# A conditioned attention block: projections three steps ahead of the scores, eight V buffers, new orders within a step

### What does this kernel compute?

```
x: (128, 32, 256) f32, cond: (128, 256)
scale, shift = split(cond @ W_ada.T + b_ada)
h = layernorm(x) * (1 + scale) + shift
q = h @ Wq.T (16 heads of 16);  c = h @ Wkd.T;  k, v = c @ Wku.T, c @ Wvu.T (4 heads of 16)
q, k = rope(q), rope(k)
attn = softmax(q k^T / 4)          # no mask takes effect at 32 tokens
out = x + (attn v) @ Wo.T
```

### What was edited?

The projection runs three units ahead of the scores in place of two; K's rope follows at three and its turn at two, where they were at two and one; Q's rope stays at two and its turn at one; statistics go one unit further ahead. The scale of h (`mod`) runs five units ahead in place of four, its shift still four. V gets eight buffers. VectorE, GpSimd, ScalarE and TensorE get other orders within a step, and what preceded step 0 in steps -6 to -1 is now written out call by call on each engine. The instructions of a stage stay as they were.

```diff
-V_BUFFERS = 4
+V_BUFFERS = 8
-STATS, RSTD, NORM, XT, MOD, ROUND, QKV, TURN, SCORES, HEADS, OUT, RES = 11, 7, 6, 5, 4, 3, 2, 1, 0, -1, -2, -3
+MEAN, VARIANCE, RSTD, NORM, XT, MOD, SHIFT, ROUND = 12, 11, 7, 6, 5, 5, 4, 4
+QKV, K_ROPE, K_TURN, Q_ROPE, Q_TURN, SCORES, HEADS, OUT, RES = 3, 3, 2, 2, 1, 0, -1, -2, -3
...
 GpSimd
-                groups(rstd, turn, i, RSTD_BEFORE, RSTD, QUAD)
-                at(k_rope, turn, i, QKV)
-                at(shift, turn, i, MOD)
-                at(q_rope, turn, i, QKV)
-                at(h_low, turn, i, MOD)
+                at(shift, turn, i, SHIFT)
+                if (i + RSTD) % QUAD == 0 and (not isinstance(turn, int) or i + RSTD < UNITS):
+                    rstd(turn * BODY + (i + RSTD), (i + RSTD) % BODY, QUAD)
+                at(q_rope, turn, i, Q_ROPE)
+                at(h_low, turn, i, ROUND)
+                at(k_rope, turn, i, K_ROPE)
+            rstd(0, 0, 1)
+            rstd(1, 1, 1)
+            shift(0, 0)
+            h_low(0, 0)
+            shift(1, 1)
+            rstd(2, 2, 2)
+            k_rope(0, 0)
+            h_low(1, 1)
...
 VectorE
                 at(residual, turn, i, RES)
-                at(k_turn, turn, i, TURN)
+                at(q_turn, turn, i, Q_TURN)
                 at(row_max, turn, i, SCORES)
                 at(subtract_max, turn, i, SCORES)
-                at(q_turn, turn, i, TURN)
-                at(mod, turn, i, MOD)
+                at(k_turn, turn, i, K_TURN)
                 at(inverse, turn, i, HEADS)
                 at(divide, turn, i, HEADS)
                 at(y_turn, turn, i, HEADS)
+                at(mod, turn, i, MOD)
...
 ScalarE (before: mean_ready, variance_ready, norm_ready, then:)
-                at(h_high, turn, i, ROUND)
-                at(mean, turn, i, STATS)
-                at(norm, turn, i, NORM)
-                at(variance, turn, i, STATS - 1)
-                at(qk_out, turn, i, QKV)
-                at(v_blocks, turn, i, QKV)
-                at(exps, turn, i, SCORES)
+                at(variance, turn, i, VARIANCE)
+                at(norm, turn, i, NORM)
+                at(qk_out, turn, i, QKV)
+                at(h_high, turn, i, ROUND)
+                at(exps, turn, i, SCORES)
+                at(v_blocks, turn, i, QKV)
+                at(mean, turn, i, MEAN)
+            mean(0, 0)
+            variance(0, 0)
+            mean(1, 1)
+            variance(1, 1)
+            norm(0, 0)
+            w_kv_out()
+            w_qkv_high()
+            shift_out()
+            norm(1, 1)
...
+            for u in range(8, VARIANCE):
+                mean(u, u)
+                variance(u, u)
+            norm(5, 5)
+            mean(VARIANCE, VARIANCE)
...
 TensorE
                 at(scores, turn, i, SCORES)
                 at(heads_out, turn, i, HEADS)
                 at(qkv, turn, i, QKV)
+                at(project, turn, i, OUT)
                 at(diff_t, turn, i, SCORES)
-                at(project, turn, i, OUT)
                 at(xhat_t, turn, i, XT)
+            xhat_t(0, 0)
+            xhat_t(1, 1)
+            qkv(0, 0)
+            qkv(1, 1)
+            xhat_t(2, 2)
+            xhat_t(3, 3)
+            qkv(2, 2)
+            xhat_t(4, 4)
```

More of the change, by code:

```diff
@@ L36 @@
 ROOT_D = 16.0
-STATS, RSTD, NORM, XT, MOD, ROUND, QKV, TURN, SCORES, HEADS, OUT, RES = 11, 7, 6, 5, 4, 3, 2, 1, 0, -1, -2, -3
+MEAN, VARIANCE, RSTD, NORM, XT, MOD, SHIFT, ROUND = 12, 11, 7, 6, 5, 5, 4, 4
+QKV, K_ROPE, K_TURN, Q_ROPE, Q_TURN, SCORES, HEADS, OUT, RES = 3, 3, 2, 2, 1, 0, -1, -2, -3
 BODY = 8
-FIRST, LAST = -NORM, UNITS - RES
+LAST = UNITS - RES
 FIRST_FULL = 5
-LAST_FULL = FIRST_FULL + (UNITS - STATS - FIRST_FULL) // BODY * BODY
-STATS_BEFORE = {-6: (0, 1), -5: (1, 2), -4: (2, 4), -3: (4, 6), -2: (6, 8), -1: (8, 10), 0: (10, 11)}
-RSTD_BEFORE = {-6: (0, 1), -5: (1, 2), -4: (2, 4), -3: (4, 6), -1: (6, 8)}
+LAST_FULL = FIRST_FULL + (UNITS - MEAN - FIRST_FULL) // BODY * BODY
 WARM = 9
@@ L181, in steps @@
         def steps(eng, step):
-            for i in range(FIRST, FIRST_FULL):
+            for i in range(FIRST_FULL):
                 step(0, i)
@@ L193, in at @@
                 stage(turn * BODY + (i + ahead), (i + ahead) % BODY)
[L195 to L202, removed]
         block = ctx.enter_context(nc.Block())
@@ L326, in step @@
             def step(turn, i):
-                groups(rstd, turn, i, RSTD_BEFORE, RSTD, QUAD)
-                at(k_rope, turn, i, QKV)
-                at(shift, turn, i, MOD)
-                at(q_rope, turn, i, QKV)
-                at(h_low, turn, i, MOD)
+                at(shift, turn, i, SHIFT)
[12 more added lines that the diff above has]
+            h_low(1, 1)
+            shift(2, 2)
+            q_rope(0, 0)
+            h_low(2, 2)
+            rstd(4, 4, 2)
+            k_rope(1, 1)
+            shift(3, 3)
+            q_rope(1, 1)
+            h_low(3, 3)
+            k_rope(2, 2)
+            rstd(6, 6, 2)
             steps(pool, step)
@@ L422, in step @@
                 at(residual, turn, i, RES)
-                at(k_turn, turn, i, TURN)
+                at(q_turn, turn, i, Q_TURN)
                 at(row_max, turn, i, SCORES)
                 at(subtract_max, turn, i, SCORES)
-                at(q_turn, turn, i, TURN)
-                if isinstance(turn, int) and i == -MOD:
-                    scale()
-                at(mod, turn, i, MOD)
-                if isinstance(turn, int) and i == -MOD:
-                    w_qkv_low()
+                at(k_turn, turn, i, K_TURN)
                 at(inverse, turn, i, HEADS)
@@ L434, in step @@
                 at(y_turn, turn, i, HEADS)
+                at(mod, turn, i, MOD)
+            scale()
+            mod(0, 0)
+            w_qkv_low()
+            mod(1, 1)
+            k_turn(0, 0)
+            mod(2, 2)
+            mod(3, 3)
+            q_turn(0, 0)
+            k_turn(1, 1)
+            mod(4, 4)
             steps(dve, step)
@@ L441, in _, with w_kv_out, w_qkv_high, shift_out @@
             act.dma_start(const_in_sb[:], consts).then_inc(const_in, 16)
[L442 to L457, removed]
+            def w_kv_out():
+                act.wait_ge(kv_done, 1)
+                act.activation(w_qkv_sb[:, :, DQ:], pt_ps[:, 0:KT * 2 * GD].rearrange("p (k n) -> p k n", k=KT),
+                               ACT.Copy).then_inc(w_ready, 1)
+            def w_qkv_high():
+                act.wait_ge(w_q_in, 16)
+                act.wait_ge(w_ready, 1)
+                act.activation(w_hi_sb[:], w_qkv_sb[:], ACT.Copy).then_inc(w_hi_done, 1)
+            def shift_out():
+                act.wait_ge(const_in, 16)
+                act.wait_ge(ada_done, 2)
+                for k in range(KT):
+                    act.activation(shift_sb[:, k], y_ps[:, k * P:(k + 1) * P], ACT.Identity,
+                                   bias=b_ada_sb[:, KT + k:KT + k + 1]).then_inc(shift_ready, 1)
+            def mean(u, n):
+                p, at_n = n % LOADS, n % STAT_BUFFERS
                 if later(u, STAT_BUFFERS):
                     act.wait_ge(rstd_done, u - STAT_BUFFERS + 1)
[L461 to L467, removed]
+                if later(u, 1):
+                    act.wait_ge(mean_done, u)
+                act.wait_ge(x_in[p], (16 // LOADS) * (u - p) + 16)
+                act.wait_ge(const_ready, 3)
                 act.activation(unused_sb[:, 0], x_sb[:, bass.ds(u, 1), :].rearrange("p u d -> p (u d)"), ACT.Copy,
@@ L472, in variance @@
                 at_n = n % STAT_BUFFERS
+                if later(u, 1):
+                    act.wait_ge(stats_done, u)
+                act.wait_ge(mean_done, u + 1)
+                act.wait_ge(const_ready, 3)
                 act.activation(unused_sb[:, 1], x_sb[:, bass.ds(u, 1), :].rearrange("p u d -> p (u d)"), ACT.Square,
@@ L475, in variance, with norm @@
                                accum_out=var_sb[:, at_n:at_n + 1]).then_inc(stats_done, 1)
-            def norm_ready(u, n):
+            def norm(u, n):
+                at_n = n % STAT_BUFFERS
                 act.wait_ge(rstd_done, u + 1)
@@ L481, in norm_ready @@
                     act.wait_ge(xt_done, u - 1)
-            def norm(u, n):
-                at_n = n % STAT_BUFFERS
+                act.wait_ge(const_ready, 3)
                 act.activation(
@@ L523, in step @@
             def step(turn, i):
[L524 to L528, removed]
-                at(h_high, turn, i, ROUND)
[L530 to L540, removed]
-                    at(mean, turn, i, STATS)
-                at(norm, turn, i, NORM)
-                if not ahead_of_loop:
-                    at(variance, turn, i, STATS - 1)
-                at(qk_out, turn, i, QKV)
-                at(v_blocks, turn, i, QKV)
-                at(exps, turn, i, SCORES)
+                at(variance, turn, i, VARIANCE)
@@ new lines, in step @@
+                at(norm, turn, i, NORM)
+                at(qk_out, turn, i, QKV)
+                at(h_high, turn, i, ROUND)
```

(48 more changed lines are left out.)

### Where does the old version spend its time?

How to read it: one execution, slowest core, us unless ns; L and a number is a source line. 1 busy time by engine, 2 the same in 40 slices (tenths; PEclk the granted TensorE clock), 3 DMA queues, 4 the chain that set the end, 5 groups by cost and what they waited for, 6 DMA issues and landing times.

```text
span 200.5 us, 4334 instructions
## 1 busy us (share of the span) xinstructions
PE 162.0 (81%) x1062; PEld 143.1 (71%) x1062; DVE 130.0 (65%) x292; ACT 118.4 (59%) x389; POOL 145.6 (73%) x281
## 2 busy tenths in 40 slices
PE   7601625878999899899898899989998899889782
PEld 7500423666888788788887788778888889778671
DVE  0120002577887788778786888688877788867762
ACT  2436678866777677757675777577664564434110
POOL 4153558798889888888798889888997797965200
PEclk9975555899999999999999999999999999999999
DMA  5960000000132122222322222221111112121102
GB/s 200 300 194 0 0 0 16 13 16 13 31 75 71 41 82 75 48 61 72 83 48 62 66 68 66 61 66 41 42 35 43 43 39 65 18 67 39 39 26 78
DMA packets 28448, 12.06 MB, mean 60 GB/s; under 512 B 19536, under 2 KB 28176, under 8 KB 28432
## 3 DMA queue, kind: packets, MB, share of 16 engines
q1 hardware_dynamic: 28144, 11.12, 21.0%
q10 hardware_dynamic: 288, 0.76, 1.0%
HBM read 5.57 MB, written 4.19 MB: 49 GB/s over the span
## 4 chain that ended last, share of the span: by engine, by line
POOL 34%; PE 26%; issue 19%; ACT 15%; DVE 4%; POOLq 1%; ACTq 1%
POOL h_sb L279 7%; POOL k_swap_sb L307 6%; PE s_ps L587 5%; PE o_ps L633 5%; PE qkv_ps L611 4%; POOL k_rope_sb L300 4%; POOL rstd_sb L269 4%; ACT unused_sb L473 4%; POOL q_rope_sb L320 4%; POOL h_lo_sb L291 4%; PE y_ps L646 4%; ACT unused_sb L468 4%; ACT xhat_sb L485 4%; PE pt_ps L622 3%; PE o_ps L555 2%
## 5 line engine op out<-in xcount | busy, mean ns | idle before, releaser
L587 PE MATMUL s_ps<-k_bd_sb,q_t_sb 128*128 128x128 f32 x256 | 37.1, 289 | 13.5 <-issue 9.7
L587 PEld LDWEIGHTS s_ps<-k_bd_sb,q_t_sb 128*128 128x128 f32 x256 | 31.9, 195 | 20.6 <-issue 15.9
L320 POOL TENSOR_TENSOR q_rope_sb<-qk_sb,const_in_sb 128x512 f32<-128x512 f32 x32 | 41.0, 1283 | 0.0
L495 ACT ACTIVATE h_hi_sb<-h_sb 128x256 fp32r<-128x256 f32 x32 | 13.4, 417 | 39.0 <-POOL h_sb L279 39.0
L633 PE MATMUL o_ps<-w_o_sb,y_t_sb 128*128 128x256 f32 x128 | 33.1, 381 | 0.8 <-DVE x_sb L407 0.8
L646 PE MATMUL y_ps<-v_bd_sb,prob_t_sb 128*128 128x68 f32 x256 | 32.3, 269 | 0.0
L646 PEld LDWEIGHTS y_ps<-v_bd_sb,prob_t_sb 128*128 128x128 f32 x256 | 31.1, 192 | 0.2 <-ACT prob_t_sb L521 0.2
L371 DVE TENSOR_REDUCE max_sb<-s_ps 128x16 f32<-128x512 f32 x32 | 21.9, 686 | 12.1 <-PE s_ps L587 12.0
L300 POOL TENSOR_TENSOR k_rope_sb<-qk_sb,const_in_sb 128x128 f32<-128x128 f32 x32 | 14.6, 457 | 20.8 <-ACT qk_sb L503 20.8
L356 DVE STREAM_TRANSPOSE k_t_sb<-k_rope_sb 128x128 f32<-128x128 f32 x32 | 10.0, 311 | 28.0 <-POOL k_rope_sb L313 27.8
L512 ACT ACTIVATE v_bd_sb<-qkv_ps 32x64 f32<-32x64 f32 x128 | 27.4, 214 | 1.1
(11 more groups left out here) (47 smaller groups left out, 278.6 us busy)
## 6 DMA issues: line engine op xcount, KB each, us to landing
x_sb<-x SPq DMA_DIRECT2D x32, 128.0 KB, 2.3
out<-x_sb SPq DMA_DIRECT2D x32, 128.0 KB, 1.7
k_bd_sb<-k_t_sb SPq DMA_DIRECT2D x128, 16.0 KB, 1.8
ada_sb<-ada_t ACTq DMA_DIRECT2D x1, 640.0 KB, 4.4
w_qkv_sb<-w_q_t SPq DMA_DIRECT2D x1, 256.0 KB, 4.8
w_o_sb<-w_o_t SPq DMA_DIRECT2D x1, 256.0 KB, 3.6
const_in_sb<-consts ACTq DMA_DIRECT2D x1, 100.0 KB, 4.4
w_kv_sb<-w_kv SPq DMA_DIRECT2D x1, 96.0 KB, 4.8
```

Of the source, the lines that this page charges most:

```text
L320: pool.tensor_tensor(q_rope_sb[:, p].rearrange("p r s c -> p s r c"), qk_sb[:, p, 0:DQ].rearrange("p (r c) -> p r c", c=HD).unsqueeze(1).b ...
L587: last = pe.matmul(s_ps[:, g * P:(g + 1) * P], q_t_sb[:, p, g * J:(g + 1) * J].rearrange("p j t -> p (j t)"), k_bd_sb[:, p, g].rearrange(" ...
```

### How long did it take before?

| | before |
|---|---|
| measured, three runs | 202.9, 204.79, 204.99 us (median 204.79) |
| profiled execution | 202.46 us, span 200.5 us |
| TensorE busy (matmul; weight load) | 162.0 us; 143.1 us |
| VectorE busy | 130.0 us |
| ScalarE busy | 118.4 us |
| GpSimd busy | 145.6 us |
| chain that ended last | GpSimd 34%, TensorE 26%, issue 19%, ScalarE 15%, VectorE 4% |
| mean granted TensorE clock | 0.94 (0.50 from 20 to 30 us, 1.00 from 40 us on) |

### Faster or slower?

The edit saved 13.0% of the run time.

The changed kernel takes 177.34 us (median of four runs, 176.74 to 177.55) where the kernel before takes 203.84 us (202.38 to 204.99): a ratio of 0.8698, with an interval from 0.8626 to 0.8771. The span of the profiled execution falls from 200.5 to 175.4 us. Ratios compare fast executions alone; of the kernel with ScalarE's statistics moved, in the table further on, only a slow execution was profiled, so its cells stay empty.

The account below looks back on a forecast made before the run. The prediction took a ring of waits between engines, no engine alone, to bound the loop, with TensorE setting the step afterwards. It summed 204.8 - 11.5 (steps) - 4 (start) + 1 (V buffers) = 190 us, range 183 to 198.

Parts of the forecast that it names:

- a ring of waits: Loop between 60 and 120 us and beyond: rounding waits 20.6 us for GpSimd's shift, k_rope 8.2 for ScalarE's copy, to 140 us.
- The forecast's estimate for GpSimd: GpSimd in the loop: 4.2 us busy a unit, some 4.4 us with its own small gaps.
- more than a step for K's transfer: Loop: the new order leaves K's transfer more than a step, so the scores' 2.8 us wait for it falls away.
- GpSimd's order: Loop on GpSimd: shift starts from a mod a step old, rounding gets time behind q_rope, k_rope comes last; waits fall away.
- 4.66 us for a step that TensorE sets: 31 steps of the scores: about 4.66 us each in place of 5.03, so 11.5 us less.
- 4 us less: Before step 0: the written-out order saves part of ScalarE's 9.9 us idle time between 10 and 40 us, 4 us.
- 1 us more: Start, on GpSimd: zeroing and marking twice the V buffers adds perhaps 1 us while loads still land.
- the way to the other side: Loop: ScalarE's copy and rounding ahead of h_low and k_rope make steps 5.2 us, kernel 207 us; slower by over 1%: 0.04.

### Why was the prediction right in its direction and wrong in its size?

The main cause is a pair of changes that work together: the projection runs three units ahead of the scores, and ScalarE copies each projection out before it rounds the next unit. In the kernel before, the copy stood behind that rounding and three statistics, so that shift, rounding, statistics, copy, k_rope and the next shift closed a loop of waits in every step. The kernel before with these two changes (and Q's rope moved along with GpSimd's other work) took 188.95 us against 204.09, its steps 4.48 in place of 5.03 us: 17.1 of the 25.1 us that the span lost. It began its scores 3.3 us later than the kernel before (37.3 against 34.0 us), which leaves 13.8 us.

The rest has two parts. With the other orders and the shorter start (normalisation six units ahead, as before, where the trial had seven) the span goes from 186.7 to 179.6 us: of these 7.1 us, 5.4 lie in earlier first scores and 2.0 in the steps, and the drain gives 0.3 back; the runs don't divide them by cause. The calls written out ahead of step 0 bring the span from 179.6 to 175.4 us, 4.2 us. 13.8 + 7.1 + 4.2 = 25.1 us.

What each half of the pair is worth by itself stays open. The distance alone gave 196.33 us against 203.0, but with Q's rope a unit late, which the pair's run put right. On ScalarE's side, only the statistics were taken out of the loop at a distance of two: 200.71 us against 203.0.

**Right: a ring of waits held the steps, and TensorE set them after.** The forecast said that no engine alone bound the loop, and that with the ring open TensorE would. In the kernel after TensorE is busy 19.75 of 20 us between 120 and 140 us, and the chain that ended last is TensorE for 71%, from 60 to 98 us without a gap. The forecast's estimate for GpSimd, 4.4 us a unit, held too: 58.47 us for 107 instructions between 60 and 120 us, 8 to a unit, are 4.4 us, and it is nearly full as well.

**Right, but only in part: more than a step for K's transfer.** The forecast gave three reasons for a shorter step: a shift that needs no fresh scale, more time for the rounding, and more than a step for the transfer of K's blocks. With the projection three units ahead and the orders as they were (Q's rope a unit late), the scores waited for no transfer between 60 and 120 us and the stretch of the scores lost 10.7 us, but they began 4.5 us later, and only 3.7 of the 10.7 us lay in the twenty full steps, 4.86 in place of 5.05 us each. It is a real reason, and alone it did not open the loop.

**Wrong in the mechanism: GpSimd's order.** The forecast gave the credit to GpSimd: shift first, k_rope last. But the order goes round, and round a step both kernels do k_rope, shift, q_rope, h_low for the same units; only rstd moved. With GpSimd's old order the steps were 4.48 us. The loop went through ScalarE: shift, rounding, three statistics, copy of the projections, k_rope, next shift, 4.56 us a turn in the chain of waits of the kernel before (shifts at 107.14 and 111.70 us) and more with rstd. What opened it was ScalarE's order: with it put back in the changed kernel the rounding waited 16.0 us for the shift between 60 and 120 us, where it waits 4.5, and the time was 183.93 us, 6.6 us more. Only 2.4 of these lie in the twenty full steps, though; 4.4 lie in one step near the start, in which TensorE waited 3.57 us and then worked at a granted clock of 0.50 from 36 to 42 us. That at a distance of two this loop lies behind the other one, from one projection over k_rope, turn, transfer and scores to the projection two units later, fits the 1.4% that came of taking the statistics out of it there (200.71 us against 203.0); no run shows it more directly.

**Wrong: 4.66 us for a step that TensorE sets, the term that failed most.** It came from TensorE's busy time before, 18.58 us for 130 matmuls, 32 to a unit, 4.57 us; the 0.09 us above that are not worked out. A step without a wait takes 4.35 us in the kernel after (scores at 100.48 and 104.83 us), and the mean is 4.46. So 31 steps lost 17.7 us, not 11.5: 6.2 us of the miss. Busy time overstated the need because it grows with the waits themselves. The chain of waits of the kernel before shows the same eight matmuls of the scores behind a wait and, a step later, without one:

```profile
155.80 0.51 issue
156.31 1.13 PE s_ps L587 x8
157.44 0.84 PE y_ps L646 x8
158.28 1.11 PE qkv_ps L611 x6
159.39 0.44 PE pt_ps L622 x4
159.83 0.86 PE o_ps L633 x4
160.69 0.22 PE xt_ps L596 x2
160.91 0.89 PE s_ps L587 x8
```

Behind a wait they hold the chain 0.24 us longer, at the same granted clock of 1.00. The six groups of a unit without that wait make 0.84 + 1.11 + 0.44 + 0.86 + 0.22 + 0.89 = 4.36 us: the 4.35 us of the kernel after could be read from the kernel before. Between 60 and 120 us the busy time of 32 matmuls fell from 54.98 / 381 x 32 = 4.62 to 59.58 / 433 x 32 = 4.40 us, with the same instructions; that of their weight loads stayed, 49.78 / 382 x 32 = 4.17 and 56.05 / 431 x 32 = 4.16 us. The Trainium skill, Perfetto Trace Analysis, section Identifying the Most-Contended Engine, says that matmul busy time is no good measure of how near TensorE is to its limit, since pipelined ones look smaller in the trace. This case's traces agree: the same matmuls were busy 0.2 us a unit less where they followed one another.

**Wrong: 4 us less, and 1 us more, for the start.** Together the two terms allowed 3 us; the first scores came 7.4 us earlier, so 4.4 us of the miss. The forecast saw the idle 9.9 us of ScalarE between 10 and 40 us and took less than half of it. ScalarE's own lines show that the start was held by the order of single calls. First the kernel before:

```profile
7.46 0.38 ACT L443 ACTIVATE w_qkv_sb<-pt_ps 128x256 f32<-128x256 f32 x1 [4.49 <-PE pt_ps L572]
...
9.20 0.41 ACT L468 ACTIVATE unused_sb<-x_sb 128x256 f32<-128x256 f32 x1
...
11.63 0.60 ACT L485 ACTIVATE xhat_sb<-x_sb,nmean_sb,rstd_sb 128x256 f32<-128x256 f32 x1 [1.30 <-POOL nmean_sb L272]
...
15.25 0.60 ACT L485 ACTIVATE xhat_sb<-x_sb,nmean_sb,rstd_sb 128x256 f32<-128x256 f32 x1 [1.99 <-POOL nmean_sb L272]
```

and the kernel after:

```profile
5.52 0.42 ACT L484 ACTIVATE unused_sb<-x_sb 128x256 f32<-128x256 f32 x1 [2.52 <-DMA x_sb<-x]
...
8.46 0.59 ACT L503 ACTIVATE xhat_sb<-x_sb,nmean_sb,rstd_sb 128x256 f32<-128x256 f32 x1
...
10.66 0.60 ACT L503 ACTIVATE xhat_sb<-x_sb,nmean_sb,rstd_sb 128x256 f32<-128x256 f32 x1
```

The first mean starts at 5.52 in place of 9.20 us, because it no longer stands behind the copies of the weights, which wait 4.49 us for TensorE; and the second normalised unit follows the first after 2.2 in place of 3.6 us, because statistics of two units are done before the first rstd is waited for. With the start put back into steps the changed kernel took 181.23 us and had its first scores at 31.9 us: 5.3 of the 7.4 us belong to the written-out calls, 2.1 to the rest of the change. The 1 us for twice the V buffers can't be seen: with four of them the one run took 176.38 us and had its first scores at 26.2 us.

**Not met: the way to the other side,** another ring through ScalarE's copy and rounding with every step at 5.2 us. A loop of this kind exists: when a trial of distance and ScalarE's order in the kernel before left Q's rope one unit late, ScalarE's copy waited 17.6 us for that rope between 60 and 120 us, steps took 5.19 us and the kernel 212.45 us against 204.13. The change itself keeps clear of it.

The forecast's sum, 204.8 - 11.5 - 4 + 1, makes 190.3 us, 13.0 above 177.34; 6.2 and 4.4 us are 10.6 of these. The rest is in the base: the changed median stands 1.9 us above its span's 175.4, that of before, 204.79, from which the sum went, 4.3 above its 200.5.

### What carries over to other kernels?

In a hand-pipelined loop, close the round of each engine's order before crediting a new one: what matters is which operation stands between two that depend on each other on another engine, here a rounding and three statistics ahead of a copy. Two loops can hide one another, so that opening one alone shows little of what opening both gives. A unit more of distance removed waits in the steps, and where every stage ahead of it moved as well it lengthened the start (first scores at 37.3 and 38.5 in place of 34.0 us); the changed kernel leaves normalisation where it was and gives the start its own order, with the statistics of the first units ahead of work that waits for something else. Take TensorE's need for a step from groups of matmuls that follow one another without a wait in the chain, not from its busy time over a stretch with waits.

### What did the runs show of the hardware?

The busy time of the same 32 matmuls depends on the waits between them: 4.62 us a unit with waits, 4.40 nearly without, while their weight loads were busy 4.17 and 4.16 us; and eight matmuls of 128 columns held the chain for 1.13 us behind a wait and 0.89 us without. TensorE and GpSimd can both be nearly full at once: 59.58 and 58.47 of 60 us between 60 and 120 us in the kernel after, with the granted clock at 1.00. A wait can come with a slower clock behind it: with ScalarE's old order in the changed kernel, TensorE stood idle for 3.57 us until 36.53 us, its granted clock was 0.50 from 36 to 42 us, and that step took 9.69 us; in the changed kernel the wait at that place is 1.50 us, the granted clock stays at 1.00, and the step takes 5.27 us.
